# Encoder attention: products with the values for two score groups in every other slot, and one copy of ScalarE at another place in the third slot

## The edit

On TensorE `pv` is no longer called once in every slot. In the even slots (c = 0, 2) it is not called; in the odd slots it is called for the groups three and two slots back, one behind the other, directly behind the scores. On ScalarE, in the third slot (c = 2), the copy of transposed unit 1 stands between the third and fourth unit of exponentials instead of behind the copy of `y2T`. The line that made `jq, cq` goes.

```diff
--- before.py
+++ after.py
@@ -498,9 +498,10 @@
                 for c in range(GROUPS):
 
                     jp, cp = divmod(GROUPS * j + c - 1, GROUPS)
-                    jq, cq = divmod(GROUPS * j + c - 2, GROUPS)
                     scores(j, c)
-                    pv(jq, cq)
+                    if c % 2:
+                        for G in (GROUPS * j + c - 3, GROUPS * j + c - 2):
+                            pv(*divmod(G, GROUPS))
                     turn_probs(jp, cp, 0)
                     turn_probs(jp, cp, 1)
                     if (j, c) == (0, 1):
@@ -624,9 +625,12 @@
                         relu(j - 1, 0)
                     for n in range(4):
                         exps(j, c, n)
+                        if c == 2 and n == 2:
+                            copy_pt(jp, cp, 1)
                     if c == 2:
                         y_out(j - 1, "y2T", 1)
-                    copy_pt(jp, cp, 1)
+                    if c != 2:
+                        copy_pt(jp, cp, 1)
                     if c == 2:
                         k_out(j + 1)
                     if c == 3:
```

## The computation

```python
b, s = x.shape                              # 8, 256
h = emb[x] + _pos_encoding(s, D)            # D = 256
for l in range(L):                          # L = 4
    y = _layer_norm(h, ln_a[l, 0], ln_b[l, 0])
    qkv = jnp.einsum('bsd,tde->tbse', y, attn_w[l, :3]) + attn_b[l, :3][:, None, None, :]
    q, k, v = [t.reshape(b, s, H, DK).transpose(0, 2, 1, 3) for t in qkv]   # H = DK = 16
    scores = jnp.einsum('bhqd,bhkd->bhqk', q, k) * inv_sqrt_dk
    p = jax.nn.softmax(scores, axis=-1)
    o = jnp.einsum('bhqk,bhkd->bhqd', p, v).transpose(0, 2, 1, 3).reshape(b, s, D)
    h = h + o @ attn_w[l, 3] + attn_b[l, 3]
    y = _layer_norm(h, ln_a[l, 1], ln_b[l, 1])
    h = h + jax.nn.relu(y @ w1[l] + b1[l]) @ w2[l] + b2[l]
```

## The kernel as it stood

| | |
|---|---|
| median of 3 runs | 2061.44 us (2061.42 to 2063.63) |
| the profiled execution | 2061.77 us, span 2060.0 us |
| TensorE (PE) busy | 2017.0 us, 98% |
| TensorE weight loads (PEld) busy | 1659.5 us, 81% |
| VectorE (DVE) busy | 1294.9 us, 63% |
| ScalarE (ACT) busy | 1040.9 us, 51% |
| granted TensorE clock over the span | 0.996 |

### Its profile

One profiled execution on the slowest core, in us unless ns is written; L12 is line 12 of the kernel. 1 busy time (PEld: TensorE's weight loads), 2 busy tenths in 40 slices (PEclk: granted clock), 3 DMA queues, 4 the chain that ended last, 5 costly groups with the idle time before them and its releaser, 6 DMA issues. The chain is left out here.

```text
span 2060.0 us, 42289 instructions
## 1 busy us (share of the span) xinstructions
PE 2017.0 (98%) x16480; PEld 1659.5 (81%) x16480; DVE 1294.9 (63%) x3344; ACT 1040.9 (51%) x3525; POOL 216.3 (10%) x251
## 2 busy tenths in 40 slices
PE   7999999999999999999999998999999999999998
PEld 4788888888888888888888877788778788877776
DVE  5777676776767767767768753667776656422332
ACT  4666566665665665666666651555445631111111
POOL 1110100000000000000000000000000000334444
PEclk9999999999999999999999999999999999999999
DMA  2020000100000400000000000400000100025542
GB/s 92 13 75 7 7 2 2 71 2 1 2 2 1 158 2 2 1 2 2 1 1 2 1 2 21 166 1 1 2 1 1 63 1 11 30 87 157 170 134 64
DMA packets 27203, 69.84 MB, mean 34 GB/s; under 512 B 9920, under 2 KB 17825, under 8 KB 23680
## 3 DMA queue, kind: packets, MB, share of 16 engines
q1 hardware_dynamic: 18432, 59.42, 8.6%
q0 software_dynamic: 6400, 5.63, 1.1%
q10 hardware_dynamic: 2176, 2.10, 0.3%
HBM read 61.16 MB, written 17.40 MB: 38 GB/s over the span
## 5 line engine op out<-in xcount | busy, mean ns | idle before, releaser
L561 ACT ACTIVATE probs<-bank,nmax 128x256 f32<-128x256 f32 x1024 | 470.0, 480 | 225.3 <-DVE nmax L726 225.3
L726 DVE TENSOR_REDUCE nmax<-bank 128x2 f32<-128x512 f32 x512 | 322.1, 681 | 78.1 <-PE bank L402 78.1
L415 PE MATMUL bank<-ident,probs 128*128 128x128 f32 x2048 | 280.9, 277 | 9.8 <-ACT pts L570 6.8
L415 PEld LDWEIGHTS bank<-ident,probs 128*128 128x128 f32 x2048 | 229.3, 141 | 57.4 <-issue 25.5
L570 ACT ACTIVATE pts<-bank 128x512 f32<-128x512 f32 x256 | 156.9, 613 | 170.6 <-PE bank L415 169.0
L447 PE MATMUL bank<-yT,weights 128*128 128x256 f32 x1024 | 238.1, 381 | 0.9 <-ACT aT L584 0.9
L459 PE MATMUL bank<-weights,aT 128*128 128x256 f32 x1024 | 231.6, 379 | 0.2 <-ACT rT L576 0.2
L561 ACT ACTIVATION_READ_ACCUMULATOR probs<-bank,nmax 128x1 f32 x1024 | 216.9, 212 | 0.0
L459 PEld LDWEIGHTS bank<-weights,aT 128*128 128x128 f32 x1024 | 191.9, 190 | 25.7 <-issue 0.6
L734 DVE COPY pts<-bank 128x512 f32<-128x512 f32 x256 | 175.6, 686 | 58.5 <-PE bank L415 54.9
L447 PEld LDWEIGHTS bank<-yT,weights 128*128 128x128 f32 x1024 | 188.2, 191 | 23.3 <-ACT aT L584 1.3
(11 more groups left out here) (221 smaller groups left out, 2928.7 us busy)
## 6 DMA issues: line engine op xcount, KB each, us to landing
wqkv<-in_experts SPq DMA_DIRECT2D x16, 1024.0 KB
weights<-in_wtok SPq DMA_DIRECT2D x4, 2048.0 KB, 10.5
wqkv<-in_experts SPq DMA_DIRECT2D x16, 512.0 KB
expert_rows<-xT_all SPq DMA_DIRECT2D x10, 546.0 KB, 16.8
xrows<-expert_rows SPq DMA_DIRECT2D x16, 273.0 KB
weights<-in_wtok SPq DMA_DIRECT2D x3, 1024.0 KB, 4.8
wqkv<-in_wqkv SPq DMA_DIRECT2D x1, 3072.0 KB, 17.9
weights<-in_shared SPq DMA_DIRECT2D x1, 3072.0 KB, 12.9
```

Of the source, the lines that this page charges most:

```text
L415: last = pe.transpose(g[:, (NT * x + kb) * P:(NT * x + kb + 1) * P], p[:, x, kb * P:(kb + 1) * P], ident[:])
L561: last = nc.scalar.activation(probs[u % 8][:, x, :], g[:, x * S:(x + 1) * S], ACT.Exp, bias=nmax[j % 2][:, col:col + 1], accum_out=rsum[j ...
L726: nc.vector.tensor_reduce(nmax[j % 2][:, col:col + 2], g[:].rearrange("p (x s) -> p x s", x=2), AX.X, ALU.max, negate=True).then_inc(s_max, 1)
```

## Timing with the edit

The edit cost 0.58% of the run time.

The changed kernel takes 2072.47 us (median of 6 runs, 2068.9 to 2073.68), the kernel before in the same comparison 2060.69 us. The ratio is 1.0058, 95% interval [1.0048, 1.0068]: slower by 11.8 us.

A forecast was written before the change was run, and what follows sets the result against it. The prediction took TensorE to set the encoder's pace at 38.2 us a job. Its terms, -11 for switches, -7 for the early copy and +24 for the y2T wait, made about +6 us: 2066 us, range 2054 to 2074.

The forecast's parts named there:

- TensorE sets the pace and nothing hides a wait on it: Encoder: TensorE's blocks follow almost without a gap, 38.2 us a job; the added wait is hidden nowhere, lacking other slack.
- Fewer switches save 0.34 us a job, 11 us: TensorE's pv blocks: pairing them saves 0.15 to 0.20 us twice a job, about 0.34, over 32 jobs 11 us.
- The early copy removes 0.22 us a job, 7 us: Third slot's last transposes: ScalarE's earlier copy removes their wait of 0.22 us a job, 7 us.
- TensorE then waits 0.7 to 0.8 us for y2T, 24 us: Third slot, first ffn_up block: TensorE arrives about 608.0, y2T comes free near 608.7; wait 0.7 to 0.8 a job, 24 us.
- The second slot has slack: o_norm comes some 0.3 us later and the exponentials absorb it: Second slot: o_norm some 0.3 us later, absorbed by the exponentials; no cost in the sum.
- The way to a gain: a cheap switch from scores to transposes, and a wait of only 0.4 us: Scores-to-transposes switch cheap as pv's, y2T wait 0.4 us: gains 0.3 us a job, 2052 us; faster by over 0.2%: 0.24.

## Looking back

### Why the prediction was right on the direction and short on the size

The main cause of the 11.8 us: in the third slot TensorE, freed of `pv`, reaches the first `ffn_up` product 0.75 us before ScalarE has copied `y2T` for it, and some 0.5 us before VectorE has freed the bank that it writes. So most of the time taken out of this slot is waited away, while the fourth slot pays for two groups. The third slot takes 9.44 us. With `y2T` copied ahead of the last exponentials and the product written to another bank it takes 8.60, and the kernel is then 16.9 us faster than the kernel before (2042.5 us against 2059.3) instead of 11.8 slower.

Point by point:

- *TensorE sets the pace and nothing hides a wait on it.* Right. Four slots at 8.59, 10.48, 9.44 and 10.04 us make a job of 38.55 against 38.21, +0.34, which is about 10.5 us over the 31 jobs whose third slot has the `ffn_up` product. In PE's trace the way from the first block of scores to the last grew by 10.4 us. The remaining 1.3 us is not placed; the interval of the measurement, 9.9 to 14.0 us, takes in 10.5.
- *Fewer switches save 0.34 us a job, 11 us.* Right in kind, too large. Two groups of `pv` back to back take 1.88 to 1.89 us against 2 x 1.01, which is 0.13 to 0.14 saved, not 0.15 to 0.20. Slots 0 and 1 go from 19.20 to 19.07 us; slots 2 and 3, both freed of waits, from 18.78 (with only ScalarE's copy moved) to 18.64. That is 0.27 us a job, 8.4 us over 31 jobs. The profile shows why only that. Behind the scores the weight loads wait 0.33 us whether `pv` or transposes follow, so a pair saves only one switch behind `pv`, with its 0.20; and the loads of a double block are busy for 1.69 us, 0.07 more than twice the 0.81 of a single one. The Trainium skill, page TensorEngine Tiling (Array Packing), section Key Properties, says that a change of tiling mode drains TensorE; the trace agrees, with those waits of 0.33 and 0.20 us at the switches from 32-row scores and from 32-column `pv` blocks to another shape.
- *The early copy removes 0.22 us a job, 7 us.* Right. With the copy moved and nothing else the third slot goes from 9.84 to 9.61 us and the kernel from 2059.3 to 2051.0 us. It is also what keeps the batching from being worse: batching without it costs 22.7 us, because the last transposes then wait 1.02 us in nearly every job.
- *TensorE then waits 0.7 to 0.8 us for y2T, 24 us.* Right, slightly small. The `ffn_up` block starts 0.75 us after the 0.87 that the transposes ahead occupy, and then takes 1.92 us to the next block instead of 1.82. Both together are the 0.84 us between 9.44 and 8.60: 26 us over 31 jobs. The profile's own sum of this wait, 17.9 us, is smaller because it counts the wait from the modelled end of the transposes. The 0.10 goes with weights that are no longer loaded ahead of the product. Before the change the first load leads the product by 0.11 us (609.13 against 609.24); behind the wait for the bank, with `y2T` early, it leads by 0.03 (605.20 against 605.23) and the block takes 1.89; behind the wait for `y2T` both start at 611.70. The first line is of the kernel before, the second of the one with `y2T` early:

```profile
609.13 1.60 PEld L447 LDWEIGHTS bank<-yT,weights 128*128 128x128 f32 x8
...
605.20 1.59 PEld L447 LDWEIGHTS bank<-yT,weights 128*128 128x128 f32 x8 [0.53 <-issue]
```

- *The second slot has slack: o_norm comes some 0.3 us later and the exponentials absorb it.* Right for TensorE. `o_norm`, VectorE's last step on the attention output, does wait now (14.7 us in total over the encoder, once in nearly each job, against 0.2). The exponentials behind it do not absorb this but end about 0.4 us later in the slot; yet the slot is longer only by what the second block adds, 9.60 + 1.88 - 1.01 = 10.47.
- *The way to a gain: a cheap switch from scores to transposes, and a wait of only 0.4 us.* Neither came: that switch costs 0.33 us like the one to `pv`, and the wait is 0.75.
- The sum by measured terms is -8.4 - 7.1 + 26 = +10.5, where the forecast had -11 - 7 + 24 = +6 and named 2066 us. Two terms were mis-sized, both so that the sum came out too low: the gain from the switches is 2.6 us smaller than forecast, and the cost at `y2T` is 2 us larger. The wait itself is 0.75 us a job, as forecast, and the 0.10 behind it was not counted.
- What the forecast did not see, without harm to its sum: a second wait directly ahead of the first. With `y2T` early the third slot fell only to 9.15 us, since the bank that the product writes was still being read by VectorE's `q_out`. With the bank changed and `y2T` late it stayed at 9.44. The later wait hides the earlier one: removing the later alone gives 0.29 us, the earlier alone nothing, both together 0.84.

### What to carry to other kernels

Taking work off the pacing engine in one stretch gains only if the next thing that it reads and the next buffer that it writes are ready that much sooner; look for both, since a second wait may end only 0.3 us before the one that ends last. Work moved to another stretch is paid there in full, so compare the two stretches and not the busy sum. When two edits come together, time them apart: here moving ScalarE's copy was worth -8.3 us, and pairing the `pv` blocks cost 22.7 us alone and about 21 on top of the moved copy (ratios 1.0058 against 0.9957).

### What the runs showed of the hardware

The price of a change of shape on TensorE depends on what runs before it: the weight loads stood 0.33 us behind a block of 32-row scores, 0.20 us behind a block of 32-column `pv`, and merging two `pv` blocks was worth 0.13 to 0.14 us. The `ffn_up` block took up to 0.10 us longer to the next block when it had to wait for a semaphore: 1.92 us behind the wait for `y2T` and 1.89 behind the one for the bank, against 1.82 without a wait.
